# Expert stage written out over its 39 segments, with all masks built ahead of the products

**Profiler page.** The page is one execution under the profiler, slowest core; times in us unless marked ns, Lnnn a source line. Parts: engine busy times, 40 slices in busy tenths (PEclk is TensorE's granted clock), DMA queues, the critical chain, the costliest instruction groups (busy, mean ns, idle before and its releaser), DMA issues.

```text
span 370.0 us, 6995 instructions
## 1 busy us (share of the span) xinstructions
PE 293.6 (79%) x2029; PEld 255.5 (69%) x2031; DVE 235.5 (64%) x868; ACT 225.9 (61%) x617; POOL 187.3 (51%) x192
## 2 busy tenths in 40 slices
PE   1897999899999899999989999999795033568640
PEld 0676888888889788888988888898675023235420
DVE  3577578754567776566777656676745554187890
ACT  2778998788687878878787886878583110110000
POOL 4466677677367656466765646685700106200054
PEclk9999999999999999999999999999899656569995
DMA  8992060632000000000000000000000002400011
GB/s 245 383 325 43 0 115 1 115 62 55 0 2 3 1 2 1 0 0 0 0 0 0 0 2 1 3 1 2 0 3 1 0 0 73 161 2 1 0 43 71
DMA packets 6250, 15.85 MB, mean 43 GB/s; under 512 B 784, under 2 KB 3024, under 8 KB 6224
## 3 DMA queue, kind: packets, MB, share of 16 engines
q0 software_dynamic: 2192, 7.15, 8.4%
q1 hardware_dynamic: 3184, 7.36, 5.6%
q10 hardware_dynamic: 848, 1.03, 0.9%
HBM read 17.60 MB, written 2.13 MB: 53 GB/s over the span
## 4 chain that ended last, share of the span: by engine, by line
PE 41%; DVE 22%; ACT 15%; issue 12%; POOL 4%; DMA 2%; DVEq 1%; ACTq 0%; POOLq 0%
PE banks L961 7%; PE banks L996 7%; PE banks L978 5%; ACT pp L427 4%; PE banks L1007 3%; PE banks L967 3%; PE banks L997 3%; ACT oT_hi L376 2%; PE banks L976 2%; ACT pp L434 2%; PE banks L1143 2%; PE banks L954 2%; DVE banks L642 2%; DVE pp L507 2%; POOL scratch_rows L353 2%
## 5 line engine op out<-in xcount | busy, mean ns | idle before, releaser
L276 POOL TENSOR_TENSOR qs<-qs,tab_sb 128x512 f32<-128x512 f32 (+1 forms) x48 | 53.7, 1120 | 44.0 <-ACT qs L383 44.0
L996 PE MATMUL banks<-pp,values 128*128 128x256 f32 x128 | 41.5, 406 | 7.9 <-ACT pp L427 6.4
L279 POOL TENSOR_TENSOR qs<-qs 128x512 f32<-128x512 f32 x32 | 41.6, 1300 | 9.3 <-DVE qs L507 5.2
L382 ACT ACTIVATE qs<-banks 64x512 f32<-64x512 f32 (+1 forms) x48 | 25.1, 523 | 32.3 <-PE banks L961 26.3
L978 PE MATMUL banks<-kt,qs 128*128 128x264 f32 x128 | 42.5, 414 | 0.0
L327 POOL TENSOR_TENSOR experts<-experts,tern_h 128x512 f16<-128x512 f16 (+1 forms) x32 | 39.8, 1247 | 1.8 <-DVE tern_h L617 1.8
L1007 PE MATMUL banks<-w_hi,oT_hi 128*128 128x256 f32 x128 | 38.6, 302 | 1.9 <-DVE oT_lo L507 1.9
L1007 PE MATMUL banks<-w_lo,oT_hi 128*128 128x256 f32 x128 | 35.9, 281 | 0.0
L1007 PE MATMUL banks<-w_hi,oT_lo 128*128 128x256 f32 x128 | 35.9, 280 | 0.0
L648 DVE RECIPROCAL small<-small 128x4 f32<-128x4 f32 x32 | 5.7, 178 | 42.6 <-ACT pp L434 42.6
L449 ACT ACTIVATE pp<-pp,small 128x256 f32<-128x256 f32 x64 | 32.3, 505 | 0.0
(11 more groups left out here) (170 smaller groups left out, 883.5 us busy)
## 6 DMA issues: line engine op xcount, KB each, us to landing
experts<-in_masks_dram POOLq DMA_DIRECT2D x8, 512.0 KB, 6.2
experts<-in_wq_dram SPq DMA_DIRECT2D x4, 512.0 KB, 12.9
experts<-in_wo_dram SPq DMA_DIRECT2D x2, 512.0 KB, 12.5
spill<-in_wo_dram SPq DMA_DIRECT2D x2, 512.0 KB, 11.9
rows<-in_x_dram SPq DMA_DIRECT2D x1, 768.0 KB, 13.5
xscore<-scratch_rows SPq DMA_DIRECT2D x2, 264.0 KB, 3.6
xscore<-scratch_rows ACTq DMA_DIRECT2D x2, 264.0 KB, 3.9
experts<-in_wk_dram SPq DMA_DIRECT2D x1, 512.0 KB, 4.6
```

The costliest lines, as they stand in the source:

```text
L276: nc.gpsimd.tensor_tensor(sw, sw, (sin_sb if width == 1 else sinq_sb)[:, :].unsqueeze(1).to_broadcast([P, width, S]), ALU.mult).then_inc(s ...
L279: nc.gpsimd.tensor_tensor(dst, dst, sw, ALU.add).then_inc(rotation_done, 1)
L996: mm(ot[:, h * S:(h + 1) * S], values[:, 0, g * D:(g + 1) * D], pT[:, h, 0:S], start=True, stop=False)
```

**Starting point.**

- time, median of 3 runs (lowest to highest): 373.06 us (372.19 to 374.69)
- profiled execution: its own time / span of its instructions: 371.82 / 370.0 us
- busy in the span: PE, DVE, ACT, POOL: 293.6, 235.5, 225.9, 187.3 us
- DMA, mean over the span: 43 GB/s

**Reference program.**

```python
logits = jnp.einsum('bsd,ed->bse', x, router_w)
probs = jax.nn.softmax(logits, axis=-1)
top1_w, top1_idx = jnp.max(probs, axis=-1), jnp.argmax(probs, axis=-1)
w_scaled = jnp.clip(jnp.round(weight / THRESH), -1.0, 1.0) * scale[:, None]
def body(out, inputs):
    e_idx, mask_e = inputs
    y = jnp.einsum('bsi,oi->bso', x, w_scaled * mask_e)
    out = jnp.where((top1_idx == e_idx)[..., None], y * top1_w[..., None], out)
```

**Modification.** The positions of all 39 segments are loaded into registers once on each of the two engines, and the loops are written out. All 39 masks go to a tile of their own, ahead of the first normalisation. ScalarE copies the row of experts before it waits for the scatters. The expert's address is worked out from the segment and its tile, so that the table of experts is no longer stored or loaded.

```diff
--- before.py
+++ after.py
@@ -112,7 +112,7 @@
         slot_u = sb("slot_u", [P, NT], u32)
         tok_u = sb("tok_u", [P, NT], u32)
 
-        seg_i = sb("seg_i", [P, 3, 4 * SEG_ROWS], i32)
+        seg_i = sb("seg_i", [P, 2, 4 * SEG_ROWS], i32)
         ct_f = probs[:, 0, :]
         lg8x = sb("lg8x", [P, TT, 8])
         idxx = sb("idxx", [P, TT, 8], u32)
@@ -123,7 +123,7 @@
         sortedT = qs[:, :, :, :, :].rearrange("p a b c s -> p (a b c s)").bitcast(fp16).rearrange("p (x k n) -> p x k n", x=2, k=KC)
         expT = values[:, :, :].rearrange("p t n -> p (t n)").bitcast(fp16)[:, 0:NT * P]
         stage_x = pp[:, :, :].rearrange("p a n -> p (a n)")[:, 0:4 * H].bitcast(fp16).rearrange("p (s x k n) -> p s x k n", s=4, x=2, k=KC)
-        stage_m = pp[:, :, :].rearrange("p a n -> p (a n)")[:, 4 * H:4 * H + 2 * P].bitcast(fp16).rearrange("p (s n) -> p s n", s=4)
+        stage_m = sb("stage_m", [P, SEGS, P], fp16)
         weighted = spill[:, :].rearrange("p (i n) -> p i n", i=NT)
 
 
@@ -224,11 +224,12 @@
 
         PARTS = ((0, 0), (0, 1), (1, 0))
 
-        def load_row(engine, table, r):
-
-            return nc.values_load_multi_w_load_instructions(
-                seg_i[0:1, table, bass.ds(4 * r, 4)], engines=[engine], min_val=0, max_val=((NT - 1) * H, E_N - 1, (NT - 1) * P)[table],
-                skip_runtime_bounds_check_because="a tile is a count of at most NT - 1 edges, and an expert lies below E_N as the last edge does")[1]
+        def load_tiles(engine, table):
+
+            unit = (H, P)[table]
+            return [nc.values_load(seg_i[0:1, table, 1 + j:2 + j], engines=[engine], min_val=max(0, j - E_N + 1) * unit, max_val=min(j, NT - 1) * unit,
+                                   skip_runtime_bounds_check_because="a tile is a count of at most NT - 1 edges, of which j lie ahead of segment j at most, and the rest are E_N - 1 experts' ends")
+                    for j in range(SEGS)]
 
         block = ctx.enter_context(nc.Block())
 
@@ -488,12 +489,12 @@
             for l in range(STEPS):
                 post_act(B - 1, l)
 
+            act.wait_ge(tl["expert_columns"], 1)
+            nc.scalar.activation(expT[:, 0:4 * P], proj[:, 0], ACT.Copy)
+            nc.scalar.activation(expT[:, 4 * P:NT * P], y_flat, ACT.Copy).then_inc(tl["expT"], 1)
             act.wait_ge(tl["scattered"], 16 * NT)
             for m in range(1, NT // 2, 2):
                 read_back(act, m)
-            act.wait_ge(tl["expert_columns"], 1)
-            nc.scalar.activation(expT[:, 0:4 * P], proj[:, 0], ACT.Copy)
-            nc.scalar.activation(expT[:, 4 * P:NT * P], y_flat, ACT.Copy).then_inc(tl["expT"], 1)
             for m in range(NT // 2):
                 act.wait_ge(tl["transposed"], m + 1)
                 nc.scalar.activation(sortedT[:, 0, :, 2 * m * P:2 * (m + 1) * P],
@@ -824,8 +825,7 @@
             exp_f = small[:, 80:80 + SEGS]
             tc(tt(exp_f, iota_j, tile_f, ALU.subtract))
             nc.vector.tensor_scalar(seg_i[:, 0, 1:1 + SEGS], tile_f, float(H), None, ALU.mult)
-            nc.vector.tensor_scalar(seg_i[:, 2, 1:1 + SEGS], tile_f, float(P), None, ALU.mult)
-            nc.vector.tensor_copy(seg_i[:, 1, 1:1 + SEGS], exp_f).then_inc(tl["tables"], 1)
+            nc.vector.tensor_scalar(seg_i[:, 1, 1:1 + SEGS], tile_f, float(P), None, ALU.mult).then_inc(tl["tables"], 1)
 
             def normalise(i):
 
@@ -843,30 +843,15 @@
                                                sortedT[:, 0, :, 2 * m * P:2 * (m + 1) * P],
                                                ALU.mult, ALU.subtract).then_inc(tl["sortedT"], 1)
 
-            def stage(r, first, between=None):
-
-                cols = load_row(mybir.EngineType.DVE, 2, r)
-                begin = 1 if first else 0
-
-                def mask(k):
-                    j = 4 * r + k - 1
-                    nc.vector.tensor_scalar(stage_m[:, k], expT[:, bass.ds(cols[k], P)], exp_f[:, bass.ds(j, 1)], None,
-                                            ALU.is_equal).then_inc(tl["masked"], 1)
-                if first:
-                    dve.wait_ge(tl["expT"], 1)
-                mask(begin)
-                for k in range(begin, 4):
-                    j = 4 * r + k - 1
-                    if k < 3:
-                        mask(k + 1)
-                    if isinstance(j, int) and j < NT:
-                        dve.wait_ge(tl["sortedT"], j // 2 + 1)
-                    need(dve, tl["segment"], j - 3)
-                    dve.wait_ge(tl["masked"], j + 1)
-                    tt(stage_x[:, k].rearrange("p x k n -> p (x k) n"), sortedT[:, :, :, bass.ds(cols[k], P)].rearrange("p x k n -> p (x k) n"),
-                       stage_m[:, k].unsqueeze(1).to_broadcast([P, 2 * KC, P]), ALU.mult).then_inc(tl["staged"], 1)
-                    if between and k < 3:
-                        between(k)
+            def mask(j):
+                nc.vector.tensor_scalar(stage_m[:, j], expT[:, bass.ds(cols[j], P)], exp_f[:, j:j + 1], None, ALU.is_equal).then_inc(tl["masked"], 1)
+
+            def stage(j):
+                if j < NT:
+                    dve.wait_ge(tl["sortedT"], j // 2 + 1)
+                need(dve, tl["segment"], j - 3)
+                tt(stage_x[:, j % 4].rearrange("p x k n -> p (x k) n"), sortedT[:, :, :, bass.ds(cols[j], P)].rearrange("p x k n -> p (x k) n"),
+                   stage_m[:, j].unsqueeze(1).to_broadcast([P, 2 * KC, P]), ALU.mult).then_inc(tl["staged"], 1)
 
             def finish(first_tile, last_tile):
 
@@ -881,22 +866,27 @@
             def normalise_pair(m):
                 normalise(2 * m)
                 normalise(2 * m + 1)
+            dve.wait_ge(tl["tables"], 2)
+            cols = load_tiles(mybir.EngineType.DVE, 1)
+            dve.wait_ge(tl["expT"], 1)
+            for j in range(SEGS):
+                mask(j)
             normalise_pair(0)
             normalise_pair(1)
             sorted_lo(0)
-            dve.wait_ge(tl["tables"], 2)
-
-            def next_pair(k):
-                normalise_pair(k + 1)
-                sorted_lo(k)
-            stage(0, True, next_pair)
-            sorted_lo(3)
-            stage(1, False)
-            nc.vector.tensor_copy(tok_u[:, :], xscore[:, :, 258]).then_inc(tl["tokens"], 1)
-            with dve.Fori(2, SEG_ROWS - 1) as r:
-                stage(r, False)
-
-            stage(SEG_ROWS - 1, False, lambda k: finish(0, 0) if k == 0 else finish(1, 2) if k == 1 else None)
+            dve.wait_ge(tl["masked"], SEGS)
+            for j in range(SEGS):
+                stage(j)
+                if j < 2:
+                    normalise_pair(j + 2)
+                if j < 3:
+                    sorted_lo(j + 1)
+                if j == 3:
+                    nc.vector.tensor_copy(tok_u[:, :], xscore[:, :, 258]).then_inc(tl["tokens"], 1)
+                if j == SEGS - 4:
+                    finish(0, 0)
+                if j == SEGS - 3:
+                    finish(1, 2)
             finish(3, 4)
             finish(5, 6)
             finish(7, 7)
@@ -1115,6 +1105,8 @@
             e_.then_inc(tl["expert_columns"], 1)
 
 
+            pe.wait_ge(tl["tables"], 2)
+            tile_at = load_tiles(mybir.EngineType.PE, 0)
             pe.wait_ge(tl["zeros"], 1)
             pe.wait_ge(tl["scattered"], 16 * NT)
             for m in (1, 2, 3, 4, 5, 1, 2, 3):
@@ -1132,26 +1124,20 @@
                                                  (xnrow, post)[m % 2][:, i % 2, kc * P:(kc + 1) * P], id_sb[:, :])
                 t_.then_inc(tl["transposed"], 1)
 
-            def multiply(r, first, between=None):
-                cols = load_row(mybir.EngineType.PE, 0, r)
-                exs = load_row(mybir.EngineType.PE, 1, r)
-                for k in range(1 if first else 0, 4):
-                    j = 4 * r + k - 1
-                    pe.wait_ge(tl["staged"], j + 1)
-                    for part in range(2):
-                        for kc in range(KC):
-                            i = mm(sums_flat[:, bass.ds(cols[k], H)], stage_x[:, k, part, kc, :],
-                                   experts[:, bass.ds(exs[k], 1), kc, :].rearrange("p a n -> p (a n)"), start=False, stop=False, skip_group_check=True)
-                    i.then_inc(tl["segment"], 1)
-                    if between and k < 3:
-                        between(k)
+            def multiply(j):
+                pe.wait_ge(tl["staged"], j + 1)
+                for part in range(2):
+                    for kc in range(KC):
+                        i = mm(sums_flat[:, bass.ds(tile_at[j], H)], stage_x[:, j % 4, part, kc, :],
+                               exp_flat[:, bass.ds(KC * H * j + kc * H - KC * tile_at[j], H)], start=False, stop=False, skip_group_check=True)
+                i.then_inc(tl["segment"], 1)
             transpose_sorted(0)
             transpose_sorted(1)
-            pe.wait_ge(tl["tables"], 2)
             pe.wait_ge(experts_ready, E_N)
```

(7 more changed lines are left out.)

**After the run.** New time over old: 1.0139, so slower.

The kernel with the whole change took 379.27 us (median of 4 runs, 377.38 to 379.50) where the kernel before took 373.52 us (median of 4, 372.19 to 374.69, one run more than in the table above): a ratio on record of 1.0139, 95% interval 1.0097 to 1.0181 (the two medians alone divide to 1.0154). It is slower by about 1.4%. The profiled execution of the changed kernel took 379.43 us, with a span of 377.5 us, 7.5 us more than the 370.0 of before.

The account below looks back on a forecast made before the run. The prediction took PE (TensorE) as the expert stage's limit once loops, loads and masks left it. It summed 373.1 - 7.6 + 0.5 = 366.0 us, range 362.5 to 370.5, with chance 0.84 of being faster by over 1%.

Parts of the forecast that it names:

- A load costs at most 0.11 us: Register loads moved ahead of the expert stage: 0.89/8 = 0.11 us each from PE's gap, so 39 take 4.3 us.
- The masks fit into the wait: VectorE's 11.19 us wait for the rows: 39 masks take 6.5 to 8.9 us; with loads, first normalisation up to 2 us late.
- TensorE becomes the limit at 0.43 to 0.48 us a segment: Steady expert stage: without loops, loads and masks, VectorE needs 0.40 us a segment at most, PE 0.48, nearer 0.43 without drain.
- 14.0 in the forecast: Stretch from 331.63 to the first closing operation at 353.23: 12.5 us plus 1.5 for slow clock, instead of 21.6.
- the forecast had 0.5 for that part: Start of the expert stage: the first segments lose their masks, saving about 0.5 us.
- 12.5 us for about 29 segments, and 1.5 us for the slow clock at first: From 331.63 to 353.23: segments at 0.43 us need 12.5 us; PE slow at clock 0.76 (331 to 338) adds an estimated 1.5.
- What follows only moves forward: After 353.23 us: closing arithmetic and eight scatters start earlier but are otherwise unchanged.
- The strongest contrary way: PE's gap is address arithmetic and issue: segments stay at 0.70 us, loads and masks add 2 us, about 375 us.
- -7.6 + 0.5 = -7.1: Whole kernel: 7.6 us gained in the steady expert stage, 0.5 us net loss from loads and masks put ahead.

**Why the prediction was wrong.**

The main cause of the slower time is the number of register loads. On VectorE and on TensorE, 37 loads of one value stand in one row behind the table of positions; on VectorE they take 14.2 us where the wait for the scattered rows is 11.2 us, and the 39 masks (6.4 us) queue up behind them. The first normalisation comes 9.3 us later after the first scatter. With the same positions read by ten loads of four values, and nothing else altered, the kernel took 369.39 us in place of 379.27, and 0.9894 of the time before (0.9855 to 0.9932).

Point by point:

- **"A load costs at most 0.11 us": the step that failed.** The prediction divided the gap of 0.89 us between TensorE's rows of four segments by the eight registers loaded in it. But the old code filled four registers with one load: the gap held two loads of 0.33 us each, not eight. The new code fills one register per load, at 0.31 us as the median, 14.2/37 = 0.38 us with the step to the next and the longer ones among them. The forecast had 4.3 us for the loads, the trace has 14.2. Sum of loads and masks: 10.8 to 13.2 us forecast, 20.6 measured, against 11.2 us of wait. The trace of before gave the count: ten load records on VectorE and twenty on TensorE, in the view of the line that issues them. The table of groups leaves queue instructions out, so a cost that is "issue" there must be looked up by its line.
- **"The masks fit into the wait": right in size, wrong in company.** They took 6.4 us, just under the 6.5 to 8.9 forecast. With the loads of four they end 0.8 us before the rows arrive. Behind the single loads they hold the first normalisation up by 6.3 us more: with the masks beside the products again and the single loads kept it came 17.5 us after the first scatter in place of 23.8, and the kernel took 374.69 us, 4.1 to 4.6 us less, though at a higher granted clock (0.938 against 0.917), whose share in that isn't known.
- **"TensorE becomes the limit at 0.43 to 0.48 us a segment": the limit was right, its size was not.** It took 0.58 us. In return for the table of experts that the change drops, the queue works out each expert's address between the matmuls: two moves, two fused register operations and an ALU operation for each segment (74, 74 and 37 records on 37 segments). With that address fixed, a segment took 0.45 us and the kernel 363.87 us, 5.5 us less than with the loads of four alone. And with the masks beside the products, where the queue had got 1.6 us ahead while the clock was low, five segments ran at 0.44 us each until the lead was gone. The idle time that this part of the forecast saw as removed was in part turned into issue time between matmuls. The stretch from TensorE's fourth segment to the first closing operation took 21.6 us before, 14.0 in the forecast and 17.4 in the trace (343.61 to 361.03): 4.2 us saved, not 7.6. With the 0.9 us saved between the first normalisation and that fourth segment it makes the 5.1 us measured; the forecast had 0.5 for that part.
- **"12.5 us for about 29 segments, and 1.5 us for the slow clock at first":** two slips that cancel. The rows of before hold 128 matmuls in that stretch, 32 segments and not 29. And the slow clock wasn't in the stretch: in the changed kernel the granted clock was 1.00 from 343.6 to 361 us, and the low stretch (0.74 between 331 and 338 us) lay ahead of it. With the address fixed the same stretch took 13.3 us (332.73 to 346.03), again at a granted clock of 1.00, so that the 14.0 of the forecast was near what arithmetic-free segments need, by luck.
- **"What follows only moves forward":** right, 16.8 us before and 16.5 after.
- **The strongest contrary way** was that each segment would still need 0.70 us, since the gap between the rows of four is arithmetic and issue and not loads; that made about 375 us. It didn't come so: the gap went, with the loads and the loop that were in it, and the 0.58 us come from arithmetic that the change brought in. The loads, which it priced at 2 us extra with the masks, were the greater part.

Checked against the whole: +9.3 - 5.1 - 0.3 = +3.9 us from the first scatter to the end, where the forecast had -7.6 + 0.5 = -7.1, and repeated in a second pair of traces (67.2 against 63.2 us). The medians differ by 5.75 us. The rest lies ahead of the stage, where the changed kernel came 3.6 and 3.0 us late in the two pairs of traces, with a granted clock of 0.58 between 276 and 282 us in the first; 3.9 and 3.6 are more than 5.75, since both executions traced of the kernel before, 371.82 and 371.62 us, lie below its median of 373.52. This late start was in no forecast, and its cause stays open. The loads of four carry the same late start and are still faster than the kernel before.

The Trainium skill, in "DMA: Bandwidth & Descriptors", section "Latency and other measured facts", gives a register load (tensor_load) a floor of about 600 ns and says that the compiler unrolls it by four to amortize it. The traces here agree with the form of that, a cost by load which several values share, and not with the figure: 0.31 us for one value and 0.34 us for four. The Trainium skill, in "Runtime: NRT & Kernel Launch", section "Instruction fetch mechanics", gives about 200 ns for each register even in bulk, and the page's section "Terms" describes such loads as coming from HBM. The loads here are from a tile in on-chip memory, and four values cost only 0.03 us more than one; for them the measurement decides.

**What to carry to other kernels.**

Count load instructions, not registers: before loads are moved out of a loop, look up how many values one load fills there, and keep that width. Work put "into a wait" goes in series with all else that is put there on the same engine's queue; add it up for each engine and compare it with the wait before the rest is counted. And when a table is dropped because its entries can be worked out, ask which queue will do the sum: here it was the one that feeds back-to-back matmuls, and 0.13 us for each group of four, 5.1 us for 39 groups, is more than the 3.4 us that ten loads of 0.34 us for that table would have taken in a wait (both are estimates from the traces; the kernel with a table loaded up front wasn't run).

**What the runs showed of the hardware.**

- A load into registers takes 0.31 us for one value and 0.33 to 0.35 for four, on both engines. While GpSimd issued its scatters, one every 1.26 us, one load in three took longer in the changed kernel, up to 0.56 us on VectorE and 0.50 us on TensorE (the maxima in the view above); on VectorE four of these loads began at 315.72, 316.99, 318.25 and 319.50 us, 0.11 to 0.13 us behind the scatters of 315.60, 316.86, 318.13 and 319.39. What they meet at isn't shown.
- Matmuls of 256 columns at a granted clock of 1.00 ran at 0.45 us for four with one register instruction on their line for the group, and at 0.58 us with five. With two on their line, in the kernel before, sixteen took 1.93 us with the last one's end, 0.48 us for four. It is the queue that is slower with five, not the matrix unit: with 1.6 us of work put ahead while the clock was low, TensorE ran five of the same segments at 0.44 us each (346.13 to 348.34 us, masks beside the products) until the lead was used up, and at 0.56 us and more from then on.
- A stretch of half clock is not a loss by itself: with 0.63 between 265 and 269 us VectorE and ScalarE of the kernel before lost nothing against the other trace, with 0.58 between 276 and 282 us the changed kernel fell from 0.8 to 3.6 us behind.
